# Cross-attention and mixture of experts on one core: the context in two loads, another order of the threshold passes, and masks moved across a branch

## What was changed

The context's load is split: its first half is issued by ScalarE's queue and its second by SyncE's, each with a semaphore, and the product of the two projection weights waits for these weights alone. VectorE takes the statistics of x two tiles at a time behind those of each batch's similarities, and makes the first guess itself from GpSimd's standard deviation. The second and third passes change places, and the copies of the third and fourth batch's similarities move behind three and five passes. The masks write to x2 instead of in place, and those of batches 0 and 1 stand ahead of the branch (and once more inside it).

```diff
-        passes = [(0, 0), (0, 1), (1, 0), (0, 2), (1, 1), (1, 2), (2, 0), (3, 0), (2, 1), (3, 1), (2, 2), (3, 2)]
+        passes = [(0, 0), (1, 0), (0, 1), (0, 2), (1, 1), (1, 2), (2, 0), (3, 0), (2, 1), (3, 1), (2, 2), (3, 2)]
...
-            sp.dma_start(wq_sb[:], wq).then_inc(ctx_loaded, 16)
-            sp.dma_start(wk_sb[:], wk).then_inc(ctx_loaded, 16)
-            sp.dma_start(ctx_sb[:], ctxT).then_inc(ctx_loaded, 16)
+            sp.dma_start(wq_sb[:], wq).then_inc(qk_loaded, 16)
+            sp.dma_start(wk_sb[:], wk).then_inc(qk_loaded, 16)
+            sp.dma_start(ctx_sb[:, TOK // 2:TOK], ctxT[:, TOK // 2:TOK]).then_inc(ctx_loaded[1], 16)
...
             def project(b):
+                pe.wait_ge(ctx_loaded[b // BPG], 16)
...
             keep_clock_up(11, IDS)
-            pe.wait_ge(ctx_loaded, 48)
+            pe.wait_ge(qk_loaded, 32)
...
+            act.dma_start(ctx_sb[:, 0:TOK // 2], ctxT[:, 0:TOK // 2]).then_inc(ctx_loaded[0], 16)
             copy_sim(0)
             copy_sim(1)
             for at, (b, i) in enumerate(passes):
-                if at in (1, 2):
-                    copy_sim(at + 1)
+                if at in (3, 5):
+                    copy_sim(at // 2 + 1)
...
+            def x_statistics(j):
+
+                dve.wait_ge(x_loaded, 16)
+                for t in (j, j + 1):
+                    nc.vector.bn_stats(stats[:, t, :], xs[:, t, :]).then_inc(dve_step, 1)
+                steps[0] += 2
+                dve.wait_ge(dve_step, steps[0])
+                for t in (j, j + 1):
+                    nc.vector.bn_aggr(mv1[:, t, :], stats[:, t, :]).then_inc(stats1_ready, 1)
+
+            def first_guess(b):
+
+                t = slice(b * TPB, (b + 1) * TPB)
+                dve.wait_ge(deviation_ready, b + 1)
+                nc.vector.scalar_tensor_tensor(guess[:, t], deviation[:, t], 0.5, mvs[:, t, 0], ALU.mult, ALU.add)\
+                  .then_inc(guess_ready[b], 1)
...
-            def mask(b):
+            def mask(b, done):
...
-                    nc.vector.scalar_tensor_tensor(att[:, j, :], sim[:, j, :], threshold[:, j:j + 1],
-                                                   att[:, j, :], ALU.is_ge, ALU.mult).then_inc(att_ready, 1)
+                    nc.vector.scalar_tensor_tensor(x2[:, j, :], sim[:, j, :], threshold[:, j:j + 1],
+                                                            att[:, j, :], ALU.is_ge, ALU.mult).then_inc(done, 1)
...
                 sim_statistics(b)
+                x_statistics(b * TPB)
+                first_guess(b)
             dve.wait_ge(const_ready, 1)
-            dve.wait_ge(x_loaded, 16)
-            for j in range(NT):
-                nc.vector.bn_stats(stats[:, j, :], xs[:, j, :]).then_inc(dve_step, 1)
-            steps[0] += NT
-            dve.wait_ge(dve_step, steps[0])
-            for j in range(NT):
-                nc.vector.bn_aggr(mv1[:, j, :], stats[:, j, :]).then_inc(stats1_ready, 1)
             for b in range(B):
                 find_threshold(b)
             choose()
+            for b in range(BPG):
+                mask(b, dve_step)
+            steps[0] += BPG * TPB
             dve.wait_ge(missed_done, 1)
...
             with dve.If(missed_rows > 0):
                 thresholds_in_general()
-            for b in range(B):
-                mask(b)
+                for b in range(BPG):
+                    mask(b, general_step)
+                dve.wait_ge(general_step, (2 * ROUNDS + 1) * NT + 1 + BPG * TPB)
+            dve.wait_ge(dve_step, steps[0])
+            nc.vector.sem_inc(att_ready, BPG * TPB)
+            for b in range(BPG, B):
+                mask(b, att_ready)
...
-            def first_guess(b):
+            def first_slope(b):
                 t = slice(b * TPB, (b + 1) * TPB)
                 pool.wait_ge(sim_stats, TPB * (b + 1))
-                step(nc.gpsimd.tensor_tensor(deviation[:, t], mvs[:, t, 1], half[:, t], ALU.pow))
-                step(nc.gpsimd.tensor_tensor(move[:, t], deviation[:, t], half[:, t], ALU.mult))
-                step(nc.gpsimd.tensor_tensor(guess[:, t], move[:, t], mvs[:, t, 0], ALU.add))
-                pool.sem_inc(guess_ready[b], 1)
+                nc.gpsimd.tensor_tensor(deviation[:, t], mvs[:, t, 1], half[:, t], ALU.pow).then_inc(deviation_ready, 1)
+                pool.wait_ge(deviation_ready, b + 1)
...
+            def first_base(b):
+                t = slice(b * TPB, (b + 1) * TPB)
+                pool.wait_ge(guess_ready[b], 1)
                 nc.gpsimd.tensor_tensor(guess_base[:, t], guess[:, t], slope_base[:, t], ALU.add)\
                   .then_inc(pool_step, 1)
...
-            first_guess(0)
+            first_slope(0)
+            first_base(0)
+            first_slope(1)
+            first_base(1)
             for at, (b, i) in enumerate(passes):
                 pool.wait_ge(signs_counted, TPB * (at + 1))
                 next_guess(b, i)
-                if at in (0, 3, 4):
-                    first_guess({0: 1, 3: 2, 4: 3}[at])
+                if at in (1, 3):
+                    first_slope({1: 2, 3: 3}[at])
+                if at in (3, 4):
+                    first_base(at - 1)
```

More of the change, by code:

```diff
@@ L237, in xattn_moe_kernel @@
         htx = xs_room[:, H:H + FB * P].rearrange("p (f t) -> p f t", t=P)
-        x_loaded, ctx_loaded, small_loaded = sem("x_loaded"), sem("ctx_loaded"), sem("small_loaded")
+        x_loaded, qk_loaded, small_loaded = sem("x_loaded"), sem("qk_loaded"), sem("small_loaded")
+        ctx_loaded = [sem(f"ctx_loaded{i}") for i in range(2)]
         raw_loaded = [sem(f"raw_loaded{i}") for i in range(2)]
@@ L258, in xattn_moe_kernel @@
         sim_done, sim_copied, sig_ready = sem("sim_done"), sem("sim_copied"), sem("sig_ready")
-        sim_stats = sem("sim_stats")
+        sim_stats, deviation_ready = sem("sim_stats"), sem("deviation_ready")
         guess_ready = [sem(f"guess_ready{b}") for b in range(B)]
@@ L402, in symmetrise @@
                 for r in range(TPB):
-                    nc.tensor.matmul(ps[:, SIM[b], r * N:(r + 1) * N], ident[:], att[:, b * TPB + r, :],
+                    nc.tensor.matmul(ps[:, SIM[b], r * N:(r + 1) * N], ident[:], x2[:, b * TPB + r, :],
                                      start=True, stop=False)
@@ L406, in symmetrise @@
                         last = nc.tensor.matmul(ps[:, SIM[b], r * N + c * P:r * N + (c + 1) * P],
-                                                att[:, b * TPB + c, r * P:(r + 1) * P], ident[:],
+                                                x2[:, b * TPB + c, r * P:(r + 1) * P], ident[:],
                                                 start=False, stop=(c == TPB - 1))
```

## The program it belongs to

```python
def attention(h, adj_raw, Wq, Wk, gamma_raw):      # h: (4, 256, 64), adj_raw = layernorm(x): (4, 256, 256)
    sim = einsum('bhnd,bhmd->bnm', Q, K) / (sqrt(d) * H)
    k = max(1, int(n * 0.3))
    threshold = top_k(sim, k)[0][:, :, -1:]
    A = sigmoid(sim) * (sim >= threshold)
    A = (A + swapaxes(A, -1, -2)) * 0.5
    gamma = sigmoid(gamma_raw)
    return (1 - gamma) * adj_raw + gamma * A

x = x + attention(ctx_512, layernorm(x), Wq, Wk, gamma_raw)
x = x + moe(layernorm(x), router_w, gate_w, up_w, down_w)   # 1024 tokens, E = 8, K = 2, F = 688
```

## Where the time went without the edit

| | |
|---|---|
| median of 3 runs | 208.25 us (206.61 to 208.97) |
| the profiled execution, its own time | 209.19 us |
| its span in the trace | 207.5 us |
| TensorE busy | 164.5 us (79%) |
| VectorE busy | 145.9 us (70%) |
| ScalarE busy | 109.1 us (53%) |
| GpSimd busy | 90.7 us (44%) |

### One profiled run, no edit

The page is one execution under the profiler, slowest core; times in us unless marked ns, Lnnn a source line. Parts: engine busy times, 40 slices in busy tenths (PEclk is TensorE's granted clock), DMA queues, the critical chain, the costliest instruction groups (busy, mean ns, idle before and its releaser), DMA issues.

```text
span 207.5 us, 3386 instructions
## 1 busy us (share of the span) xinstructions
PE 164.5 (79%) x1151; PEld 154.5 (74%) x1151; DVE 145.9 (70%) x406; ACT 109.1 (53%) x239; POOL 90.7 (44%) x138
## 2 busy tenths in 40 slices
PE   7995000089962689999999999999999999999910
PEld 7543000089851688999999999999999999999910
DVE  2245977979788839876967958949949949936400
ACT  2047489960623015757757757757747657554000
POOL 3036765301700376000681781871872853605380
PEclk9999999999995579999999999999999999999995
DMA  3999000001152024919539639639659420402240
GB/s 78 303 370 346 12 2 2 0 2 65 39 205 91 26 81 110 349 54 316 133 43 339 163 49 354 148 100 329 110 148 339 54 59 5 49 0 27 27 52 0
DMA packets 18419, 25.82 MB, mean 124 GB/s; under 512 B 6816, under 2 KB 12448, under 8 KB 18400
## 3 DMA queue, kind: packets, MB, share of 16 engines
q1 hardware_dynamic: 14544, 20.53, 29.0%
q0 software_dynamic: 3856, 5.06, 15.0%
HBM read 21.35 MB, written 4.49 MB: 125 GB/s over the span
## 4 chain that ended last, share of the span: by engine, by line
PE 65%; DVE 15%; POOL 6%; issue 4%; ACT 4%; DMA 2%; POOLq 0%; DVEq 0%; ACTq 0%
PE ps L531 16%; PE ps L490 11%; PE ps L496 11%; PE ps L491 11%; PE ps L379 4%; PE ps L369 2%; PE ps L480 2%; PE ps L541 2%; ACT att L630 2%; PE ps L372 2%; PE ps L553 2%; DMA xg<-xn_rows,gather_ids 2%; POOL out L1210 2%; DVE att L842 1%; DVE oh_lo L919 1%
## 5 line engine op out<-in xcount | busy, mean ns | idle before, releaser
L1210 POOL DMA_INDIRECT out<-y,scatter_ids x24 | 39.9, 1661 | 56.8 <-DVE y L1019 52.2
L490 PE MATMUL ps<-xt_hi,w_hi 128*128 128x288 f32 (+1 forms) x176 | 50.4, 301 | 0.2 <-DVE att L989 0.2
L491 PE MATMUL ps<-xt_hi,w_lo 128*128 128x288 f32 (+1 forms) x176 | 49.4, 295 | 0.0
L286 DVE TENSOR_TENSOR w_lo<-raw,w_hi 128x688 fp32r<-128x688 f32 (+2 forms) x48 | 39.9, 849 | 0.2
L496 PE MATMUL ps<-xt_lo,w_hi 128*128 128x288 f32 (+1 forms) x176 | 38.1, 298 | 0.0
L1200 POOL DMA_INDIRECT xg<-xn_rows,gather_ids x24 | 27.6, 1151 | 20.9 <-DVE gather_ids L967 13.9
L490 PEld LDWEIGHTS ps<-xt_hi,w_hi 128*128 128x128 f32 (+1 forms) x176 | 32.6, 185 | 0.5 <-DVE att L989 0.4
L491 PEld LDWEIGHTS ps<-xt_hi,w_lo 128*128 128x128 f32 (+1 forms) x176 | 32.8, 187 | 0.0
L690 ACT CAST w_hi<-raw 128x688 fp32r<-128x688 f32 (+1 forms) x42 | 32.5, 791 | 0.2
L496 PEld LDWEIGHTS ps<-xt_lo,w_hi 128*128 128x128 f32 (+1 forms) x176 | 28.0, 186 | 0.2 <-DVE xt_lo L981 0.2
L531 PE MATMUL ps<-h_hi,w_hi 128*128 128x288 f32 (+1 forms) x84 | 25.2, 305 | 0.0
(11 more groups left out here) (152 smaller groups left out, 285.1 us busy)
## 6 DMA issues: line engine op xcount, KB each, us to landing
raw<-in_down SPq DMA_DIRECT2D x8, 640.0 KB
raw<-in_gate SPq DMA_DIRECT2D x8, 624.0 KB
raw<-in_up SPq DMA_DIRECT2D x8, 624.0 KB
xn_rows<-xn SPq DMA_DIRECT2D x2, 528.0 KB, 3.0
xs<-in_x SPq DMA_DIRECT2D x1, 1024.0 KB, 6.1
raw<-in_down_rest SPq DMA_DIRECT2D x16, 48.0 KB
raw<-in_gate SPq DMA_DIRECT2D x8, 64.0 KB
raw<-in_up SPq DMA_DIRECT2D x8, 64.0 KB
```

The source lines that it names most:

```text
L286: return ns.tensor_tensor(w_lo[slot][:, c0:c1], raw[slot][:, c0:c1], w_hi[slot][:, c0:c1].bitcast(F32), ALU.subtract)
L490: nc.tensor.matmul(out, w_hi[s][:, c:c + width], xt_hi[:, k, :], start=(k == 0), stop=False)
L491: nc.tensor.matmul(out, w_lo[s][:, c:c + width], xt_hi[:, k, :], start=False, stop=False)
L1210: pool.indirect_dma_start(out=out_rows, in_=y[e % 2][t][:], in_offset=None, out_offset=bass.IndirectOffsetOnAxis(ap=scatter_ids[0:rows, c: ...
```

## Measured

Run time went up by 2.8%.

The changed kernel takes 212.35 us (median of 4 runs, 212.27 to 214.05) against 207.43 us before (205.38 to 208.97): slower, ratio 1.0276 with a 95% interval of 1.0197 to 1.0354.

What follows compares the result with a forecast made beforehand. A relay of ScalarE, GpSimd and VectorE was taken to bound the kernel up to the branch, TensorE behind it. Context -0.2 us (already in the walk), order +1.7 and masks +0.3 gave about +2.0: 210.2 us, between 208.2 and 212.3.

Steps and rivals of the forecast that it cites:

- The copies hold the first search back: ScalarE, GpSimd and VectorE queues: fourth copy at 24.4 us, its statistics at 26.0, so first search at 27.1 us.
- Plus 1.7 us for the order: Passes and searches: later copies stall the relay, so the third search starts at about 34.9 instead of 33.14 us.
- the searches then run nearly without waits: VectorE's threshold searches: after pass (1,2) starts near 28.3 us, hardly any waits, third search at about 34.9 us.
- The rest of the new order: VectorE: statistics of x in its waiting time do not shorten the walk, because the fourth copy sets the first search.
- Plus 0.3 us for the masks: At the branch: TensorE's first sums start after four masks and the branch; first residual 0.3 us later against 47.56.
- Minus 0.2 us for the early context: TensorE's start: its first real weight load stood idle only 0.23 us for the context, so minus 0.2 us.
- The way to 206 us: Searches not held back by copies lose waits of about 1.1 us each; end near 206 us; faster by over 1%: 0.12.

Runs made afterwards that it cites:

- The order alone: The kernel before with only the change's statistics, first guesses, copies and order of passes; one context load and masks as before: 212.52 us, ratio 1.0282.

## Review

### Why the prediction had the side right and the size wrong

The main cause of the measured 4.9 us (212.35 against 207.43) is that ScalarE's copies of the third and fourth batch's similarities stand behind three and five threshold passes: from the first pass to TensorE's check for rows that the threshold searches missed it took 29.70 us, and 26.37 with the two copies put back alone. The second cause is that TensorE's symmetrised sums, which the masks now release later, begin at its lower clock: from that check to the first residual it took 8.53 us, and 6.80 with nothing changed but three more idle products (whose result nobody reads) ahead of the sums. With the two copies put back the kernel took 208.98 us, with the three idle products 209.9, with both edits 207.03. Against the kernel before beside it on the same chip these are ratios of 1.0061, 1.018 and 0.9917 (0.9875 to 0.9958), where the changed kernel had 1.0276. Which part of the change gives that last gain wasn't isolated.

- **The copies hold the first search back: right.** The prediction walked the queues of ScalarE, GpSimd and VectorE. In an execution that began with the same slow similarities as the profiled one of before (the kernel with three more idle products), the third batch's copy came at 18.86 us (forecast 18.8), the next pass at 22.54 (22.4), the fourth copy at 24.52 (24.4) and VectorE's first search for the thresholds of a batch at 27.08 (27.1).
- **Plus 1.7 us for the order: too small; it measured 2.67.** The step that failed is that "the searches then run nearly without waits". The third search was put 7.8 us behind the first and came 8.73 us behind it, at 35.81 and not at 34.9 us: VectorE waited 1.37 us for GpSimd's last guess of the third batch. Before, the second and third search had waited 1.26 and 1.10 us; only one of the two waits went away. The guess was late because the passes were: the last pass of the second batch was put at 28.3 us and came at 28.78, behind GpSimd's queue, where one step on two columns took 0.46 us and the same step elsewhere 0.20. From that pass on ScalarE made six passes nearly without a gap, and the third search could begin only behind the guess from the last of them, 7.03 us later, where 6.6 were allowed.
- **The rest of the new order: taken as nothing, it gains about 0.6 us.** With the copies put back, VectorE's own first guesses, the interleaved statistics of x and the swapped passes together took 26.37 us from the first pass to the check, against 27.02 before. So the copies' place costs 3.3 us by itself.
- **Plus 0.3 us for the masks: too small, and a term was missing.** The masks' order, with the sums at equal rate, costs 0.64 to 0.69 us: 6.80 against 6.16 us from the check to the first residual at full rate, 8.53 against 7.84 with slow sums. The missing term is the rate; the prediction has none, and its 0.3 us leaves room only for sums at the pace of before, 0.60 us for two half passes of 256 columns. In the changed kernel the idle products ahead of the sums run at the lower level, TensorE then stands idle for 1.32 us, and the products of the first two tiles' sums take 1.02 to 1.22 us: 1.7 us more (8.53 against 6.80). With the masks' move alone on the kernel before, the same stage took 8.47 us.
- **Minus 0.2 us for the early context: about nothing at a slow start, more at a fast one.** Where the warm-up products ran at the lower level throughout, TensorE's first real weight load began at 6.08 us with two loads of the context, and at 6.08 and 6.20 with one. With two it still stood idle 0.22 us, though not for the context, so the wait of 0.23 us that the forecast took off was hardly there to be won. Where the warm-up got faster, the two loads let it begin at 5.07 to 5.39 us, while a kernel with one load waited 0.52 us for the context and began at 6.09.
- **The way to 206 us didn't come to pass.** It needed a first search that the copies don't hold back, and searches without their waits of about 1.1 us. The copies did hold the first search back, to 27.08 from 23.49 us, and the third kept a wait of 1.37.
- **The range** (208.2 to 212.3) left out the clock altogether, and the measured 212.35 lies just above its upper end. Order, masks and rate, 2.67 + 0.65 + 1.7, come to 5.0 us, near the measured 4.9. That agreement is partly luck: the kernel before alone ranged from 205.38 to 208.97 us, by the ratio of 1.0276 the difference is about 5.7 us, and the traces differ by parts outside this sum (a faster start, a later gather, a slower first expert).

How firm the clock's part is: in all three traces with half of the masks ahead of the branch that follows the check and six idle products (the changed kernel, the masks alone, the copies put back) the first sums ran at the lower level, and in both with nine products at the upper. With all masks behind the branch, the sums ran at full rate in two traces and slowly in one, at the same idle time of 0.59 us. So the move makes slow sums likelier, and three more products prevented them here; that the idle time alone decides is not shown.

How firm the sizes are: the stages are read from one trace of each kernel, and the medians fit them only roughly. The order alone, on the kernel before, cost 2.8% (1.0282), the masks alone 1.9% (1.0192), and the two with the early context 2.8% (1.0276). So the costs of single parts don't add up in the medians. Slow products of the first expert explain 1.1 us in the trace of the order alone; the rest stays open.

### What to carry to other kernels

Where several engines, each with its own list to go through in order, hand work round, a copy isn't moved behind work whose next step waits for what the copy feeds: here two copies of 0.56 us in the wrong place cost 3.3 us. Walking the three queues gave each step up to the first search to within 0.15 us; the walk has to go on to the last search, since a wait moved by one engine comes back at another. A stage of TensorE that follows idle time is priced at both rates, here 6.80 and 8.53 us, and idle products are sized to last until the awaited data comes. Two traces whose starts ran at different clocks are compared from a common instruction onward, not from zero.

### What the runs showed of the hardware

TensorE's rate at the start differed between executions with the same first instructions: the 22 half passes of the warm-up took between 4.06 and 5.07 us, and the similarities after them from 1.13 to 2.07 us for four. The Trainium skill, page "TensorE: Matmul & The Clock Gate", section "Part 1: The HAM clock gate", says that the array runs at half its clock unless activity has released it, and that the number of slow products at a kernel's start varies between runs of one kernel; the traces agree, by these numbers, as far as kernels with the same start can stand for one kernel.

The clock column isn't to be read alone. For the kernel before it says 1.00 from 40 to 45 us:

```profile
40.00:45.00 5.00, 3.33 (x14) 3.06 (x14) 3.20 (x26) 4.80 (x10) 0.00 (x0) 1.00 0.01 2
```

But its 12 half passes of idle products took 2.91 us there, 0.24 each, as in the changed kernel, where the column says 0.50; 16 of them took 1.95 us later, 0.12 each. The durations decide. The Trainium skill, the same page, section "Seeing it yourself", warns that the clock's events in a trace have been seen to be unreliable; this trace agrees, by these durations.

What stays open: from the first gather to the first expert product it took between 6.58 and 8.07 us in these traces (7.27 before, 8.07 in the changed kernel). In the changed kernel the transposes of the small third gather began 4.09 us after its issue (75.09 to 79.18 us), before 3.51 (73.28 to 76.79), and with more idle products 2.87. No run isolates why. The changed kernel's first expert also took 0.5 us longer, 10.81 against 10.31 us to its first down product. That goes with the clock: the column gives 0.69 from 80 to 85 us, and the first products took 0.44 us where those of before took 0.29.
